# Last attention: scores less the maximum four pairs behind the plain scores, maxima turned one slot later

**Profile.** One profiled execution on the slowest core, in us unless ns is written; L12 is line 12 of the kernel. 1 busy time (PEld: TensorE's weight loads), 2 busy tenths in 40 slices (PEclk: granted clock), 3 DMA queues, 4 the chain that ended last, 5 costly groups with the idle time before them and its releaser, 6 DMA issues.

```text
span 434.7 us, 7335 instructions
## 1 busy us (share of the span) xinstructions
PE 343.1 (79%) x2950; PEld 210.7 (48%) x2950; DVE 293.2 (67%) x529; ACT 179.7 (41%) x366; POOL 109.1 (25%) x158
## 2 busy tenths in 40 slices
PE   1675486990599787789988999899998999998770
PEld 0562353450146454645957655455454545554460
DVE  4685689999804386500052478889888988865777
ACT  2483347420246341100023166666656656563320
POOL 5771055996601010000000001211211112125013
PEclk9999588996689979979998599999999999999965
DMA  7600000002210000000000000000000000000000
GB/s 286 281 1 2 1 0 0 2 0 54 99 68 0 0 2 3 0 2 0 2 0 2 0 2 2 2 2 2 2 2 4 2 1 3 2 0 2 0 1 24
DMA packets 4901, 9.25 MB, mean 21 GB/s; under 512 B 2306, under 2 KB 2690, under 8 KB 4482
## 3 DMA queue, kind: packets, MB, share of 16 engines
q1 hardware_dynamic: 4868, 8.79, 5.5%
HBM read 8.51 MB, written 0.54 MB: 21 GB/s over the span
## 4 chain that ended last, share of the span: by engine, by line
DVE 44%; PE 43%; issue 4%; ACT 4%; POOL 3%; DMA 1%; SPq 0%; DVEq 0%; POOLq 0%; ACTq 0%
PE ps L1160 9%; PE ps L1133 7%; DVE negm L1610 7%; PE ps L1181 5%; PE ps L1166 3%; PE ps L1172 3%; DVE arena L1479 3%; DVE recipT L1626 2%; DVE arena L1480 2%; DVE arena L1482 2%; DVE sumsT L1620 2%; DVE arena L1459 2%; PE ps L1052 2%; DVE arena L1481 1%; DVE arena L1691 1%
## 5 line engine op out<-in xcount | busy, mean ns | idle before, releaser
L1610 DVE TENSOR_REDUCE negm<-ps 128x2 f32<-128x512 f32 x128 | 85.3, 678 | 27.2 <-PE ps L1160 26.4
L791 ACT ACTIVATE probT<-ps 128x512 f32<-128x512 f32 x128 | 69.5, 595 | 54.8 <-PE ps L1166 54.8
L1160 PE MATMUL ps<-wq,zr 32*128 32x256 f32 x512 | 84.6, 418 | 0.8 <-DVE negm L1610 0.8
L1166 PE MATMUL ps<-zmax,wq 32*128 32x256 f32 x512 | 76.3, 404 | 0.0
L1160 PEld LDWEIGHTS ps<-wq,zr 32*128 32x128 f32 x512 | 53.5, 192 | 27.8 <-DVE negm L1610 14.7
L594 POOL TENSOR_TENSOR o<-raw,recipT 128x256 f32<-128x256 f32 x32 | 23.5, 736 | 136.6 <-DVE recipT L1626 110.5
L857 PE MATMUL ps<-inv,pack_c 128*128 128x128 f32 (+2 forms) x114 | 39.3, 491 | 15.3 <-DVE arena L1482 14.4
L1166 PEld LDWEIGHTS ps<-zmax,wq 32*128 32x128 f32 x512 | 48.0, 186 | 3.7 <-DVE zmax L1615 2.4
L1181 PE MATMUL ps<-probT,zp 128*32 128x256 f32 x512 | 40.5, 389 | 0.8 <-ACT raw L797 0.8
L857 PEld LDWEIGHTS ps<-inv,pack_c 128*128 128x128 f32 x114 | 19.3, 213 | 32.3 <-DVE arena L1482 15.3
L1133 PE MATMUL ps<-u,arena 128*128 128x512 f32 (+42 forms) x128 | 31.9, 411 | 1.1 <-DVE u L1588 1.1
(11 more groups left out here) (326 smaller groups left out, 636.1 us busy)
## 6 DMA issues: line engine op xcount, KB each, us to landing
pack_p<-in_p SPq DMA_DIRECT2D x1, 1372.5 KB, 10.3
fwd<-in_fwd SPq DMA_DIRECT2D x1, 1024.0 KB, 8.2
inv<-in_inv SPq DMA_DIRECT2D x1, 1024.0 KB, 13.0
fwd<-mix_shifted SPq DMA_DIRECT2D x4, 256.0 KB
x<-mix_shifted SPq DMA_DIRECT2D x4, 256.0 KB
kq_fwd<-in_kq_fwd SPq DMA_DIRECT2D x1, 768.0 KB, 6.2
mphi<-in_mphi SPq DMA_DIRECT2D x1, 512.0 KB, 11.1
pack_c<-in_c SPq DMA_DIRECT2D x1, 351.5 KB, 4.5
```

Source lines behind the costliest of these rows:

```text
L791: nc.scalar.activation(probT3[:, h % 8, :], ps[:, 3 + h % 3, :], ACT.Exp, scale=float(C) ** -0.5).then_inc(sem("exp3"), 1)
L1160: return mm(ps[:, h % 3, t * N:(t + 1) * N], zr[r, q // 4 * N + t * P:q // 4 * N + (t + 1) * P], wq[r, q % 8, :], start=True, stop=True, t ...
L1166: return mm(ps[:, 3 + h % 3, c * N:(c + 1) * N], wq[r, q % 8, c * P:(c + 1) * P], zmax3[r, q % 2, :], start=True, stop=True, tile_position ...
L1610: V.tensor_reduce(negm[:, h // 4 % 2, :, 32 * (h % 4)], ps[:, h % 3, :].rearrange("p (t n) -> p t n", t=2), AX_X, ALU.max, negate=True).th ...
```

**Starting point.**

| what | value |
|---|---|
| median time of 3 runs | 436.05 us (432.17 to 437.23) |
| the profiled execution's own time | 436.51 us |
| its span | 434.7 us |
| busy: TensorE, VectorE, ScalarE, GpSimd | 343.1, 293.2, 179.7, 109.1 us |
| row maxima (L1610, VectorE), 128 of them | 85.3 us busy, 678 ns each |
| plain scores (L1160, TensorE), 512 records | 84.6 us busy, 418 ns each |
| scores less the maximum (L1166, TensorE), 512 records | 76.3 us busy, 404 ns each |
| mean granted TensorE clock, whole span | 0.908 of full speed |

**Task.**

```python
def _L3_attn_ref(x, Wk, Wq, Wv, Wu, bu):
    EMB = 32
    HEADS = 16
    B, T = (8, 256)
    q = (x @ Wq).reshape(b, t, h, e)
    k = (x @ Wk).reshape(b, t, h, e)
    v = (x @ Wv).reshape(b, t, h, e)
    scale = e ** (-0.25)
    q = q * scale
    k = k * scale
    dot = jnp.einsum('bthe,bshe->bhts', q, k)
    att = jax.nn.softmax(dot, axis=-1)
    out = jnp.einsum('bhts,bshe->bthe', att, v).reshape(b, t, h * e)
    return out @ Wu + bu
...
t = t + _L3_attn_ref(_ln_t(t), L3_attn_Wk, L3_attn_Wq, L3_attn_Wv, L3_attn_Wu, L3_attn_bu)
```

**Patch.**

`LAG` becomes 4 in place of 3, so the scores less the maximum of a pair are computed four slots after its plain scores. The transposition of a quad's maxima, and the sum that follows it, move from even slots to odd slots, one slot later. All work that is tied to the other parity (the keys of the next batch, the weighed tokens, the inverted sums) moves by one slot with them, and the pipeline has one more slot.

```diff
-LAG = 3
+LAG = 4
 WEIGHED3, OUT3 = LAG + 2, LAG + 12
@@ ScalarE
             for k in range(PAIRS + LAG + 5):
-                if k % 2 and 0 <= (k - WEIGHED3 - 2) // 2 < QUADS3:
+                if k % 2 == 0 and 0 <= (k - WEIGHED3 - 2) // 2 < QUADS3:
                     weighed_tokens((k - WEIGHED3 - 2) // 2)
...
-                if k % 8 in (3, 5) and k // 8 + 1 < B:
-                    keys(k // 8 + 1, k % 8 // 5)
+                if k % 8 in (4, 6) and k // 8 + 1 < B:
+                    keys(k // 8 + 1, k % 8 // 6)
@@ TensorE
                     if less:
                         if half == 0:
-                            if k % 2:
+                            if k % 2 == 0:
                                 pe.wait_ge(sem("zmax3"), s // 4 + 1)
...
-                if k % 2 == 0 and 0 <= (k - 2) // 2 < QUADS3:
-                    if k == 2:
+                if k % 2 and 0 <= (k - 3) // 2 < QUADS3:
+                    if k == 3:
                         pe.wait_ge(sem("keys_ready"), 2)
-                    if (k - 2) % 8 in (2, 4) and (k - 2) // 8 + 1 < B:
-                        pe.wait_ge(sem("keys_ready"), 2 * ((k - 2) // 8) + 3 + (k - 2) % 8 // 4)
+                    if (k - 1) % 8 in (4, 6) and k // 8 + 1 < B:
+                        pe.wait_ge(sem("keys_ready"), 2 * (k // 8) + 3 + (k - 1) % 8 // 6)
                     if (k - 1) % 8 == OUT3 % 8 and k > OUT3:
                         pe.wait_ge(sem("y3_ready"), (k - 1 - OUT3) // 8 + 1)
-                    turn_max((k - 2) // 2)
-                if k % 8 in (3, 5) and k // 8 + 1 < B:
-                    pe.wait_ge(sem("zmax3"), (k - 1) // 2)
-                    keys(k // 8 + 1, k % 8 // 5)
+                    turn_max((k - 3) // 2)
+                if k % 8 in (4, 6) and k // 8 + 1 < B:
+                    pe.wait_ge(sem("zmax3"), (k - 2) // 2)
+                    keys(k // 8 + 1, k % 8 // 6)
                 if k % 8 == OUT3 % 8 and OUT3 <= k:
-                    pe.wait_ge(sem("zmax3"), min((k - 1) // 2, QUADS3))
+                    pe.wait_ge(sem("zmax3"), min((k - 2) // 2, QUADS3))
                     out_rows((k - OUT3) // 8)
-                if k % 2 and 0 <= (k - WEIGHED3) // 2 < QUADS3:
+                if k % 2 == 0 and 0 <= (k - WEIGHED3) // 2 < QUADS3:
...
-                if k % 2 == 0 and 0 <= (k - WEIGHED3 - 1) // 2 < QUADS3:
+                if k % 2 and 0 <= (k - WEIGHED3 - 1) // 2 < QUADS3:
                     weigh_tokens((k - WEIGHED3 - 1) // 2, 1)
@@ VectorE
                 if k < PAIRS:
                     row_max(2 * k)
-                if k % 2 == 0 and 0 <= (k - 2) // 2 < QUADS3:
-                    tokens_and_max((k - 2) // 2)
-                if k % 2 and 0 <= (k - WEIGHED3 - 2) // 2 < QUADS3:
+                if k % 2 and 0 <= (k - 3) // 2 < QUADS3:
+                    tokens_and_max((k - 3) // 2)
+                if k % 2 == 0 and 0 <= (k - WEIGHED3 - 2) // 2 < QUADS3:
                     invert_sums((k - WEIGHED3 - 2) // 2)
```

**After the run.** Run time went up by 45.5%.

The changed kernel takes 633.54 us (median of 4 runs, 630.26 to 636.88) against 435.18 us before (432.17 to 437.23): a ratio of 1.455, 95% interval 1.446 to 1.465. The forecast was 477 us with a range of 463 to 492. The direction was right; the loss is nearly five times as large as forecast.

What follows compares the result with a forecast made beforehand. The prediction took TensorE and VectorE together, at full granted clock, to bound the last attention's loop, with TensorE the limit after the change. Terms: 51 - 10.6 + 1.7 = +42 us, giving 477 us, range 463 to 492.

Steps and rivals of the forecast that it cites:

- rows shared, at full clock: Loop slots with both streams: eight rounds in place of four, 0.85 us more per slot, +51 us in 60 slots.
- waits for the maxima that fall away: TensorE in the loop: no more waiting for the just finished pair's maxima before transposing them, -10.6 us at most.
- the additional slot: End of the pipeline: one more slot, costing about 1.7 us.

**Why the prediction had the direction right and the size wrong.**

The main cause: with a lag of four pairs the plain and the lagging heads of a slot use the same 32-row groups of TensorE. This makes the score matmuls of the two streams take turns. It also takes from the loop what brought the clock back up before: the granted clock falls to 1.2 GHz in the first slots of both kernels, rises to 2.4 GHz in the kernel before, and stays at 1.2 GHz in the changed one. With the two streams put into four row groups again, and all else as changed, the kernel took 432.19 us instead of 633.54, at a granted clock of 1.00 in the loop; with the rows shared and nothing else changed, the old kernel took 636.2 us at 0.50.

The span grew by 194.5 us. It divides by the time of 31 quads (a quad is four heads, two slots), taken between the first and the last writing of the inverted sums. They took 136.7 us in the kernel before, 317.9 in the changed kernel, 128.2 in the changed kernel with the rows put apart, and 171.3 in the changed kernel with one burst of eight matmuls of 128 x 128 by 256 columns ahead of its first shared slot, which ran the shared rows at full clock.

| term | forecast, us | measured, us |
|---|---|---|
| rows shared, at full clock | +51 | +43.1 (171.3 - 128.2) |
| waits for the maxima that fall away | -10.6 | -8.5 (128.2 - 136.7) |
| loop at half clock | none | +146.6 (317.9 - 171.3) |
| the additional slot (forecast at the end; it shows ahead of the first quad) | +1.7 | +2.9 (rows apart) |
| what else delays the first quad, not taken apart | none | +10.3 (13.2 - 2.9) |
| rest | none | +0.1 |

Each span is that of one execution, and the times of one kernel spread by 4 to 7 us, so the small terms are rough.

- That heads four pairs apart share rows, and that records on the same rows take turns, was right (a matmul has two records in the trace). The prediction saw that 8 records in two row groups took as long as 16 in four, 1.13 and 1.15 us, and gave each of 60 slots 0.85 us more. At full clock the 16 records of a shared slot took 2.10 us. With the rows apart they took 1.14 to 1.37 us (six slots from 340 to 352 us), not always 1.15, and the loop lost 0.77 us a slot (43.1 us over the 56 slots with both streams among these quads). The Trainium skill, "TensorE: Matmul & The Clock Gate", section "Why this matters for your kernels", says that small-K matmuls in distinct row groups run concurrently; the four starts within 0.03 us in the kernel before (383.66 to 383.69 us) agree.
- That the wait ahead of the transposed maxima costs about 10 us and falls away was right: with the rows apart, at full clock, the idle time ahead of them went from 8.7 us in 120 us to 0.0, and 31 quads took 8.5 us less. The changed kernel itself shows 0.0 too, but there TensorE is never idle for anything.
- The step that failed was silent: the prediction took the full clock of the loop before (1.00 from 300 to 340 us) for the loop after, and so put the cost of a half clock at nothing. In the changed kernel the loop ran at 0.50 from 240 to 580 us, and this cost 146.6 us. With the full clock from the first shared slot on, by the early burst, the kernel took 480.27 us, close to the forecast 477 and inside its range. That it came so close is in part luck, as this run also holds the burst of some 5 us, and the term of the shared rows measured 8 us less than forecast.
- The warning stood in the trace of the kernel before: its loop, too, is at half clock in its first slots. The windows of the kernel before at the start of its loop (stretch; length; busy time of PE, PEld, DVE, ACT, POOL with instructions; granted clock; DMA share; GB/s):

```profile
236.00:238.00 2.00, 1.31 (x9) 0.59 (x3) 0.65 (x2) 0.48 (x2) 0.13 (x1) 0.50 0.00 0
244.00:248.00 4.00, 4.00 (x21) 2.59 (x20) 2.13 (x5) 0.47 (x1) 0.00 (x0) 0.50 0.00 0
248.00:252.00 4.00, 4.00 (x34) 2.75 (x35) 1.93 (x4) 2.39 (x5) 0.00 (x0) 0.89 0.01 4
252.00:256.00 4.00, 4.00 (x52) 2.17 (x51) 2.60 (x6) 2.88 (x6) 0.00 (x0) 1.00 0.00 0
```

What TensorE did there, in the kernel before and then in the changed kernel (timelines, cut at the dots: start, length, line, records; L1160 are plain scores, L1166 the scores less the maximum):

```profile
246.02 0.63 PE L1160 MATMUL ps<-wq,zr 32*128 32x256 f32 x1
246.02 0.63 PE L1166 MATMUL ps<-zmax,wq 32*128 32x256 f32 x1
...
247.44 1.22 PE L857 MATMUL ps<-inv,pack_c 128*128 128x256 f32 x2
248.10 0.97 PE L1154 MATMUL ps<-own,g 128*128 128x256 f32 x2
249.00 0.48 PE L1160 MATMUL ps<-wq,zr 32*128 32x256 f32 x1
```

```profile
247.30 1.22 PE L1166 MATMUL ps<-zmax,wq 32*128 32x256 f32 x3
248.45 1.22 PE L857 MATMUL ps<-inv,pack_c 128*128 128x256 f32 x2
249.11 0.99 PE L1154 MATMUL ps<-own,g 128*128 128x256 f32 x2
250.03 1.23 PE L1160 MATMUL ps<-wq,zr 32*128 32x256 f32 x4
```

The first slots, with plain scores in two row groups and a full-array matmul or none, ran at 0.50. In the kernel before the clock rose at about 249 us (0.54 from 248 to 249, then 1.00), after the first slot with all four row groups and two full-array matmuls (L857, L1154). In the changed kernel the same two matmuls follow a slot in two row groups, and the clock stays at 0.50. A reader of these rows should ask what brings the clock up here, and whether the change leaves it in place. The change took the four row groups away.

- Busy time does not foretell the clock here. The Trainium skill, "TensorE: Matmul & The Clock Gate", section "What's actually happening", says that activity releases the throttle, the clock being set by how busy TensorE has been recently. Read as busy time this does not fit: the changed kernel was busy 40.00 of 40 us at 0.50, and the same slots were busy 120.00 of 120 us at 1.00 behind a burst. The measurement decides.

What stays open: which property of the slots raises the clock was not taken apart. The runs show only that it rose behind slots with four row groups, with no burst added, in two kernels, and did not behind slots with two in 340 us. The runs with a burst, with work added in every slot, and with the rows shared in the old kernel are single runs.

**What to carry to other kernels.**

When two streams of small matmuls are interleaved, work out for every lag which 32-row groups meet in one slot: a lag that is a multiple of the period (here four pairs are eight heads, and the rows repeat every four heads) puts both on the same rows, 2.10 us for 16 records in place of 1.15 at full clock. Another order of the lagging stream puts them apart again; here that gave back the whole loss. Don't carry the granted clock of the old loop over to a new one; look where the old loop got its clock, and whether that work survives. If a loop keeps a clock that it can't raise by itself, try one short burst of matmuls over the whole array ahead of it: here a burst of eight, some 5 us long, took the kernel from 633.54 to 480.27 us (one run).

**What the runs showed of the hardware that was not expected.**

The same slots, in the same order, run steadily at either level of the clock. In the changed kernel they ran at 0.50 from 240 to 580 us, with TensorE busy 340.00 of these 340 us; behind a single burst of eight matmuls of 128 x 128 by 256 columns they ran at 1.00, equally never idle, for at least 120 us. Also, work added to every slot of a loop bound by TensorE made the kernel faster, 594.17 us (one run) against 633.54, with the loop at a granted clock of 1.00 in place of 0.50.
